# Layer 0 of a two-layer graph kernel: gathers in one row through two three-bank PSUM units, transposes and codes by turns in one bank

## The chip, the cores and the metric

The kernel runs on one core of a Trainium2 chip. TensorE (PE) multiplies and writes PSUM, which has eight banks of 512 fp32 columns in each of 128 partitions; VectorE (DVE), ScalarE (ACT) and SyncE (SP, here it only issues DMAs) work beside it, each through its own instruction queue in program order, and they wait for one another by semaphores. The metric is the device time of one execution in microseconds (us).

## The reference, cut to what matters

Layer 0 takes, for every node, the maximum of the feature rows of its neighbours; layer 1 is a graph attention step, which the change does not touch.

```
def layer0(X, adj):                       # X 8192 x 128, adj 8192 x 8192, about 0.8% ones
    mask = adj != 0
    vals = max over j with mask[i, j] of X[j, :]
    return where(any(mask[i]), vals, 0)
x = layernorm(x + layer0(x, adj))
x = layernorm(x + attention(x, adj, W, a))
```

## The kernel before

Layer 0 turns the masked maximum into matrix products. The 8192 rows of `adj` go in 16 chunks of 512 nodes (`c`), which become the 512 columns of every tile. The 8192 neighbours go in 65 blocks of 127, in 13 groups of 5 (`g`). For each block and each chunk column a *code* is made: TensorE turns the 0/1 block (`transposes`, four 128x128 products into `ps_t`), ScalarE copies it out (`take_transposed`, into `adj_t`), TensorE multiplies it with `rank_w` (`ranks`, into `ps_c`), which numbers the neighbours in a block, and ScalarE copies the result to `code` and, with a Relu, to `first` (`take_code`). VectorE compares `code` with k to get a one-hot selection of each column's k-th neighbour in each of five blocks (`select`, one 128x2560 instruction). TensorE multiplies the features by that selection (`gather`: three bf16 products of 512 columns, because the fp32 features are split into three bf16 parts), and VectorE keeps the running maximum in `best`.

The work is laid out in rows. A row is one pick number k (0 to 4) of one group: 5 blocks are gathered, 15 products. A chunk has 65 rows (`j`), the kernel 1040. In each row TensorE also transposes and ranks one block of the group that comes two groups later, and ScalarE also converts a piece of `adj` three groups ahead (`convert`: a Sign into `adj_b`, and a Relu into `pen_o`, which SP stores for layer 1 and whose end lets SP load the next piece into `adj_i`).

PSUM before: banks 0 to 4 hold the five gathers of a row, drained by VectorE as two pairs (`keep_pair`, L887 to L894, 1024 columns) and a solo (`keep_solo`, L897 to L902, 512 columns); bank 5 holds *extras*, bank 6 codes, bank 7 two halves for transposes. In a row TensorE goes: transposes, pair 0, pair 1, `ranks`, solo. A pair is refilled after its own drain (`pair_kept`).

Where some column has a sixth neighbour in a block, an extra pick follows (`select_first` at L905, `gather_first` at the row's end, `keep_extra` at L911 in the next row behind pair 0). A seventh and later neighbours take further rounds: TensorE waits in `gather_more` for a selection that VectorE makes at L922. How many are needed is only known at run time, so both engines branch on a word that ScalarE packs (`sum_excess` and `make_fields` in row k = 1, `pack_fields` in row k = 3, with a small DMA by SP between).

`keep_extra` before waits for pair 0's own drain, since both update `best[:, 0]`, and after its instruction waits for its own end (`x_maxed`). At k = 0 ScalarE does not write a code before VectorE has finished the last extras of the group whose slot it overwrites (`groups_done`, L945).

The order on each engine is the order in which its functions are called in the loop; nothing reorders it later.

Of the kernel before, what the change touches and what calls it, by code (L numbers as in the profile page):

```python
# [5 lines left out]
P = 128  # L6
# [8 lines left out]
BLOCKS = 5  # L15
# [14 lines left out]
FLOOR = -1.0e38  # L30
NO_LOGIT = -1.0e20
# [4 lines left out]
def resnorm_graph_kernel(nc, x, adj, W, a, out):  # L36
# [16 lines left out]
    RANKS = PICKS - 1  # L53

# [4 lines left out]
    with ctx:  # L59
# [28 lines left out]
        best = sb0("best", [P, BLOCKS, CHUNK], F32)  # L88
# [58 lines left out]
        ps_g, ps_x, ps_c = ps[:, 0:BLOCKS, :], ps[:, 5, :], ps[:, 6, :]  # L147
        ps_t = ps[:, 7, :].bitcast(BF16)
# [35 lines left out]
        pair_done = [sem("pair_done0"), sem("pair_done1")]  # L184
        pair_kept = [sem("pair_kept0"), sem("pair_kept1")]
        solo_done = sem("solo_done")
        solo_kept = sem("solo_kept")
# [78 lines left out]
        def _(sp):  # L266
            for s, credit in ((groups_done, 1), (picks_ready, 1), (pair_kept[0], 1), (pair_kept[1], 1),
                              (solo_kept, 1), (maxima_kept, 1), (x_maxed, 1)):
                sp.sem_inc(s, credit)
# [139 lines left out]
        def _(act):  # L409
# [7 lines left out]
            def convert(m, g, t):  # L417

                act.wait_ge(adj_loaded[t], 16 * (m + 1))
                act.activation(adj_b[:, two_apart[g], t, :, 1:P],  # L420
                               adj_i[:, t, :].rearrange("p (b j) -> p b j", j=BJ),
                               ACT.Sign).then_inc(converted, 1)
                if not isinstance(m, int) or m > 0:
                    act.wait_ge(pen_kept[t], 16 * m)
                act.activation(pen_o[:, t, :], adj_i[:, t, :], ACT.Relu, bias=big[:, 0:1], scale=-BIG  # L425
                               ).then_inc(pen_made, 1)

            def take_transposed(u, j):
                act.wait_ge(t_done, u + 1)
                if not isinstance(u, int) or u > 1:  # L430
                    act.wait_ge(rank_done, u if j == 0 else u - 1)
                act.activation(adj_t[:, j % 2, :], ps_t[:, (j % 2) * CHUNK:(j % 2 + 1) * CHUNK], ACT.Square  # L432
                               ).then_inc(t_out, 1)

            def take_code(u, g, q):
                act.wait_ge(rank_done, u + 1)
                act.activation(code[:, three_apart[g], q, :], ps_c[:, :], ACT.Copy).then_inc(code_ready, 1)  # L437
                act.activation(first[:, three_apart[g], q, :], ps_c[:, :], ACT.Relu, bias=edge[:, 0:1]  # L438
                               ).then_inc(first_ready, 1)
# [33 lines left out]
            for g in range(2):  # L473
                for t in range(TILES):
                    convert(g, g, t)
                for q in range(BLOCKS):
                    take_transposed(g * BLOCKS + q, g * BLOCKS + q)
                    high_part(split)
                    take_code(g * BLOCKS + q, g, q)
                    if split > 0:  # L480
                        middle_part(split - 1)
                    split += 1
            for t in range(TILES):
                convert(2, 2, t)
            for g in range(split, GROUPS):
# [10 lines left out]
            with act.Fori(0, CHUNKS) as c:  # L496
                for g in range(GROUPS):
                    m = c * GROUPS + g
                    ga, gb = (g + 2) % GROUPS, (g + 3) % GROUPS
                    for k in range(PICKS):  # L500
# [8 lines left out]
                        take_code(b + 2 * BLOCKS, ga, k)  # L509
                        if k == 1:  # L510
# [126 lines left out]
        def _(pe):  # L637
            pe.wait_ge(const_ready, 1)

            def transposes(u, m, g, q):  # L640
# [3 lines left out]
                if not isinstance(u, int) or u > 1:  # L644
                    pe.wait_ge(t_out, u if j == 0 else u - 1)
                h = (j % 2) * CHUNK
                for t in range(TILES):
                    last = pe.transpose(ps_t[:, h + t * P:h + (t + 1) * P], adj_b[:, two_apart[g], t, q, :], ident[:, :])  # L648
                last.then_inc(t_done, 1)

            def ranks(u, g, q):
                j = g * BLOCKS + q
                pe.wait_ge(t_out, u + 1)
                if not isinstance(u, int) or u > 0:
                    pe.wait_ge(code_ready, u)
                    pe.wait_ge(first_ready, u)
                pe.matmul(ps_c[:, :], rank_w[:, :], adj_t[:, j % 2, :], start=True, stop=True  # L657
                          ).then_inc(rank_done, 1)
# [46 lines left out]
            with pe.Fori(0, CHUNKS) as c:  # L705
                for g in range(GROUPS):
# [4 lines left out]
                    for k in range(PICKS):  # L711
# [9 lines left out]
                        for p in range(2):  # L721
                            pe.wait_ge(pair_kept[p], b + 1)
                            for q in (2 * p, 2 * p + 1):
                                last = gather(ps_g[:, q, :], g * BLOCKS + q, picked[:, q, :])
                            last.then_inc(pair_done[p], 1)
                        if j > 0:
                            gather_more(*late)
                        ranks(b + 2 * BLOCKS, ga, k)
                        pe.wait_ge(solo_kept, b + 1)
                        gather(ps_g[:, 4, :], g * BLOCKS + 4, picked[:, 4, :]).then_inc(solo_done, 1)  # L730
# [89 lines left out]
        def _(dve):  # L820
# [65 lines left out]
            def keep_pair(b, j, c, p):  # L886
                dve.wait_ge(pair_done[p], b + 1)  # L887
                acc, got = best[:, 2 * p:2 * p + 2, :], ps_g[:, 2 * p:2 * p + 2, :]
                if j == 0:
                    dve.wait_ge(maxima_kept, c + 1)  # L890
                    dve.tensor_copy(acc, got).then_inc(pair_kept[p], 1)
                else:
                    dve.wait_ge(pair_kept[p], b + 1)
                    dve.tensor_tensor(acc, acc, got, ALU.max).then_inc(pair_kept[p], 1)  # L894

            def keep_solo(b, j, c):
                dve.wait_ge(solo_done, b + 1)  # L897
                if j == 0:
                    dve.tensor_copy(best[:, 4, :], ps_g[:, 4, :]).then_inc(solo_kept, 1)
                else:  # L900
                    dve.wait_ge(solo_kept, b + 1)
                    dve.tensor_tensor(best[:, 4, :], best[:, 4, :], ps_g[:, 4, :], ALU.max).then_inc(solo_kept, 1)  # L902
# [12 lines left out]
            def keep_extras(more, slot, q, b):  # L915
                with dve.If(more > 0):
                    rounds = rounds_of(dve, more)
                    base = dve.snap(slots, min_val=1, max_val=MAX_SLOTS)
                    keep_extra(base, b)
                    with dve.If(rounds > 1):  # L920
                        with dve.Fori(1, rounds) as e:
# [3 lines left out]
                            keep_extra(base + e, b)  # L925
                    dve.reg_add(slots, slots, rounds)

            select(0, 0, 1)
            with dve.Fori(0, CHUNKS) as c:
                for g in range(GROUPS):  # L930
# [3 lines left out]
                    for k in range(PICKS):  # L934
                        j = g * BLOCKS + k
                        b = c * CU + j
# [4 lines left out]
                        keep_pair(b, j, c, 0)  # L941
                        if j > 0:
                            keep_extras(*late, b)
# [6 lines left out]
                        keep_pair(b, j, c, 1)  # L950
                        keep_solo(b, j, c)
                        late = (more, three_apart[g], k)
                        if j == CU - 1:
                            keep_extras(*late, b)
# [5 lines left out]
                for p in range(2):  # L960
                    dve.wait_ge(pair_kept[p], (c + 1) * CU + 1)
                dve.tensor_tensor(best[:, 0:2, :], best[:, 0:2, :], best[:, 2:4, :], ALU.max).then_inc(maxima_step, 1)
                dve.wait_ge(maxima_step, 2 * c + 1)
                dve.tensor_tensor(best[:, 0, :], best[:, 0, :], best[:, 1, :], ALU.max).then_inc(maxima_step, 1)
                dve.wait_ge(maxima_step, 2 * c + 2)
                dve.wait_ge(solo_kept, (c + 1) * CU + 1)
                dve.tensor_tensor(nodes[:, bass.ds(c * CHUNK, CHUNK)], best[:, 0, :], best[:, 4, :], ALU.max
# [237 lines left out]
```

## Time and profile before

| | us |
|---|---|
| median of 3 runs | 7085.51 (7084.53 to 7097.02) |
| profiled execution | 7090.82 |
| its span, first to last instruction | 7089.1 |
| busy: TensorE products | 5840.8 |
| busy: VectorE | 6175.2 |
| busy: ScalarE | 4921.4 |

Layer 0's row loop runs from about 94 us to 4654 us of the span. Busy shares are averages over both layers; a product counts as busy for 382 ns although the next may start about 216 ns after it. A timeline line gives start, duration, engine, line of the kernel, operation, tiles and shapes, and in brackets the idle time of that engine just before, with what ended it. VectorE and ScalarE instructions overlap slightly: the next one may start some 0.1 us ahead of the printed end of the last, so their cost is read from start to start.

### The profile page before, as it was taken

How to read it: one execution, taken by the hardware profiler on the slowest of the kernel's cores; microseconds unless marked ns; L12 is line 12 of the kernel's file. 1: busy time of each engine (PE TensorE's matmuls, PEld its weight loads, DVE VectorE, ACT ScalarE, POOL GpSimd, SP SyncE). 2: the span in 40 equal slices, each digit the busy share in tenths (PEclk: the TensorE clock that was granted, in tenths of full speed). 3: DMA queues.
4: the chain of work that ended last, by engine and by line, in shares of the span. 5: the costliest groups of instructions: out<-in, count | busy, mean ns of one | idle time of the engine just before them, and what ended most of it. 6: DMA issues, size and time to landing. Idle time of an engine off the chain costs nothing.

```text
span 7089.1 us, 124937 instructions
## 1 busy us (share of the span) xinstructions
PE 5840.8 (82%) x34583; PEld 3506.3 (49%) x34583; DVE 6175.2 (87%) x7121; ACT 4921.4 (69%) x7980; POOL 5.8 (0%) x34
## 2 busy tenths in 40 slices
PE   4998989989889989999999899964776777777676
PEld 2444434444444444444444344433766667667666
DVE  7988989888889888989999888856899998999987
ACT  6776757766667667767777676634777777777775
POOL 0000000000000000000000000000000000000000
PEclk9999999999999999999999999977888998888998
DMA  3333323333333333333333333312222122221221
GB/s 104 97 96 90 96 76 93 93 87 90 90 88 96 90 88 96 98 91 93 92 97 94 84 93 90 89 39 75 62 62 62 59 62 62 62 62 59 62 62 59
DMA packets 311457, 574.55 MB, mean 81 GB/s; under 512 B 35346, under 2 KB 169190, under 8 KB 310518
## 3 DMA queue, kind: packets, MB, share of 16 engines
q1 hardware_dynamic: 301988, 561.01, 28.4%
q8 instruction: 325, 5.32, 0.3%
q10 hardware_dynamic: 8658, 4.23, 0.3%
q14 instruction: 486, 3.98, 0.2%
HBM read 422.60 MB, written 141.43 MB: 80 GB/s over the span
## 4 chain that ended last, share of the span: by engine, by line
PE 50%; DVE 26%; issue 16%; ACT 5%; DVEq 3%; ACTq 0%; DMA 0%; SPq 0%
PE ps L665 38%; DVE best L894 8%; DVE wts L1053 4%; PE ps L805 3%; DVE wts L1088 3%; DVE best L911 3%; PE ps L657 2%; PE ps L648 2%; DVE wts L1058 2%; PE ps L797 2%; ACT pen L562 2%; ACT wts L556 2%; DVEq L920 1%; DVE wts L1063 1%; DVE best L902 1%
## 5 line engine op out<-in xcount | busy, mean ns | idle before, releaser
L665 PE MATMUL ps<-sel_all,parts 128*128 128x512 bf16 x15600 | 3786.9, 382 | 203.0 <-DVE best L894 178.4
L894 DVE TENSOR_TENSOR best<-best,ps 128x1024 f32<-128x1024 f32 x2048 | 2481.2, 1216 | 174.0 <-PE ps L665 128.6
L665 PEld LDWEIGHTS ps<-sel_all,parts 128*128 128x128 bf16 x15600 | 1464.8, 99 | 1890.9 <-DVE best L894 337.8
L437 ACT ACTIVATE code<-ps 128x512 bf16<-128x512 f32 x1050 | 623.8, 594 | 1243.3 <-PE ps L657 1114.0
L797 PE MATMUL ps<-identf,wts 128*128 128x128 f32 x4096 | 592.9, 296 | 674.3 <-DVE wts L1088 673.1
L805 PE MATMUL ps<-hid,wT 128*128 128x128 f32 x8192 | 1060.7, 288 | 1.8 <-ACT wT L576 1.0
L805 PEld LDWEIGHTS ps<-hid,wT 128*128 128x128 f32 x8192 | 1028.2, 205 | 6.3 <-ACT wT L576 5.9
L797 PEld LDWEIGHTS ps<-identf,wts 128*128 128x128 f32 x4096 | 504.9, 153 | 715.4 <-DVE wts L1088 608.8
L883 DVE TENSOR_SCALAR sel_all<-code,cap_k 128x2560 bf16<-128x2560 bf16 x833 | 734.3, 882 | 142.3 <-DVE best L911 100.4
L576 ACT ACTIVATE wT<-ps 128x1024 f32<-128x1024 f32 x512 | 520.6, 1018 | 324.2 <-PE ps L805 283.5
L438 ACT ACTIVATE sel_all<-ps,edge 128x512 bf16<-128x512 f32 x1050 | 713.4, 679 | 0.0
L432 ACT ACTIVATE adj_t<-ps 128x512 bf16<-128x512 bf16 x1050 | 614.2, 585 | 120.7 <-PE ps L648 120.0
L902 DVE TENSOR_TENSOR best<-best,ps 128x512 f32<-128x512 f32 x1024 | 697.0, 681 | 0.0
L425 ACT ACTIVATE pen_o<-adj_i,big 128x635 bf16<-128x635 int32 x844 | 693.6, 822 | 0.0
L562 ACT ACTIVATE pen<-wts,half 128x2048 bf16<-128x2048 f32 x256 | 512.0, 2000 | 252.4 <-DVE dmax L1063 252.4
L1063 DVE CUSTOM_DVE_ANT_0 wts<-wts,pen 128x2048 f32<-128x2048 f32 x256 | 587.0, 2293 | 65.9 <-DVE wts L1053 48.7
L420 ACT ACTIVATE adj_b<-adj_i 128x635 bf16<-128x635 int32 x844 | 615.5, 729 | 0.0
L1088 DVE SCALAR_TENSOR_TENSOR wts<-wts,col 128x2048 f32<-128x2048 f32 x256 | 601.1, 2349 | 4.6
L569 ACT ACTIVATE wts<-wts,col 128x2048 f32<-128x2048 f32 x256 | 511.1, 1996 | 0.0
L648 PEld LDWEIGHTS ps<-ident,adj_b 128*128 128x128 bf16 x4200 | 325.2, 99 | 365.7 <-issue 102.8
L648 PE MATMUL ps<-ident,adj_b 128*128 128x128 bf16 x4200 | 414.0, 222 | 103.7 <-issue 69.4
L1053 DVE SCALAR_TENSOR_TENSOR wts<-dcol,s_all,dlow 128x2048 f32<-128x2048 f32 x192 | 450.3, 2345 | 0.2 <-DVE dlow L1042 0.2
(134 smaller groups left out, 2814.6 us busy)
## 6 DMA issues: line engine op xcount, KB each, us to landing
adj_i<-in_adj SPq DMA_DIRECT2D x848, 317.5 KB, 3.3
pen_scratch<-pen_o SPq DMA_DIRECT2D x844, 158.8 KB, 3.3
pen<-pen_scratch SPq DMA_DIRECT2D x256, 512.0 KB, 3.8
m_x<-in_x SPq DMA_DIRECT2D x16, 256.0 KB, 2.7
dcol<-d_scratch SPq DMA_DIRECT2D x1, 4096.0 KB, 12.2
out_x<-x_all SPq DMA_DIRECT2D x4, 1024.0 KB, 7.5
x_all<-in_x ACTq DMA_DIRECT2D x13, 280.0 KB, 3.9
counts<-code SPq DMA_DIRECT2D x209, 5.0 KB
```

What stands on the lines that cost most here:

```text
L425: act.activation(pen_o[:, t, :], adj_i[:, t, :], ACT.Relu, bias=big[:, 0:1], scale=-BIG).then_inc(pen_made, 1)
L438: act.activation(first[:, three_apart[g], q, :], ps_c[:, :], ACT.Relu, bias=edge[:, 0:1]).then_inc(first_ready, 1)
L648: last = pe.transpose(ps_t[:, h + t * P:h + (t + 1) * P], adj_b[:, two_apart[g], t, q, :], ident[:, :])
L665: last = pe.matmul(dst, parts[:, part, blk, :], picked, start=(part == 0), stop=(part == 2))
L797: last = pe.transpose(ps[:, 2 * ring[j] + i // 4, (i % 4) * P:(i % 4 + 1) * P], wts[:, par, b * P:(b + 1) * P], identf[:, :])
L805: last = pe.matmul(po[par], wT[:, j % 2, i * P:(i + 1) * P], hid[:, b, :], start=(b == 0), stop=(b == NT - 1))
L883: dve.tensor_scalar(sel[:, k - 1, :, :], code[:, three_apart[g], :, :], cap_k[:, k:k + 1], 128.0 - k, ALU.min, ALU.is_equal).then_inc(sel_ ...
L894: dve.tensor_tensor(acc, acc, got, ALU.max).then_inc(pair_kept[p], 1)
L902: dve.tensor_tensor(best[:, 4, :], best[:, 4, :], ps_g[:, 4, :], ALU.max).then_inc(solo_kept, 1)
L1053: dve.scalar_tensor_tensor(w, dcol[:, piece], s_all[:, bass.ds(t, 1)], dlow[:, piece], ALU.add, ALU.max).then_inc(leaky_ready, 1)
L1063: dve.tensor_tensor_reduce(w, w, pen[:, k % 2, :], 1.0, FLOOR, ALU.subtract, ALU.max, dmax4[:, par, k:k + 1]).then_inc(logit_ready, 1)
L1088: dve.scalar_tensor_tensor(w, w, col[:, par, 4:5], w, ALU.is_ge, ALU.mult).then_inc(thr_done, 1)
```

## The change

The 325 blocks of a chunk (65 rows of 5) are gathered in one running sequence that ignores row ends. It is cut into 107 units of three blocks and a tail of 2, 1 and 1, which go alternately through banks 0 to 2 and banks 3 to 5. VectorE drains a unit with one instruction of 1536 columns (L907, L910 of the changed kernel) into one of two accumulators `best[:, 0]` and `best[:, 1]`; in three successive rows one, two and two units end. A unit is refilled when its drain, two units earlier, is done. Extras go to bank 6 and into an accumulator of their own, `best_x`; `keep_extra` no longer waits for a pair's drain, nor for its own end. Codes and transposes share bank 7, so `transposes` of the next block wait until the code is copied out, and `first` is made from the copied code in SBUF instead of PSUM. `ranks` stands behind the third block of a row instead of the fourth, and `gather_more` still behind the fourth. On ScalarE the `pen_o` Relu is taken out of `convert` (`penalize`) and moved behind `take_code` of the next row. At a chunk's end the two accumulators and `best_x` are merged and `best_x` is reset.

TensorE, row k = 0 in the loop of a chunk, before (L648 transposes, L665 gathers, L657 ranks; ISA and REGISTER_ALU rows compute what the next wait compares with):

```order
L648 MATMUL ps<-ident,adj_b 128x128 x4
L716 ISA
L722 REGISTER_ALU
L665 MATMUL ps<-sel_all,parts 128x512 x12
L653 REGISTER_ALU
L655 REGISTER_ALU
L657 MATMUL ps<-adj_t,rank_w 128x512
L665 MATMUL ps<-sel_all,parts 128x512 x3
```

The same row of the changed kernel (L666 transposes, L679 gathers, L672 ranks):

```order
L666 MATMUL ps<-ident,adj_b 128x128 x4
L730 ISA
L738 ISA
L679 MATMUL ps<-sel_all,parts 128x512 x9
L671 REGISTER_ALU
L672 MATMUL ps<-adj_t,rank_w 128x512
L679 MATMUL ps<-sel_all,parts 128x512 x6
```

The rank product has moved from behind twelve gather products to behind nine.

ScalarE, row k = 1 up to the next row's copy of the transposed block, before (L432 `take_transposed`, L420 and L425 the two parts of `convert`, L437 and L438 `take_code`, L443 and L449 the count word):

```order
L432 ACTIVATE adj_t<-ps 128x512
L420 ACTIVATE adj_b<-adj_i 128x5x127
L425 ACTIVATE pen_o<-adj_i,big 128x635
L437 ACTIVATE code<-ps 128x512
L438 ACTIVATE sel_all<-ps,edge 128x512
L442 ISA
L443 ACTIVATE excess,excess_sum<-counts,edge 5x512
L449 ACTIVATE field<-excess_sum,field_w 5x1
L429 REGISTER_ALU
L432 ACTIVATE adj_t<-ps 128x512
```

The same of the changed kernel (L443, L428, L447, then L436 `penalize`, L451 `take_first`):

```order
L443 ACTIVATE adj_t<-ps 128x512
L428 ACTIVATE adj_b<-adj_i 128x5x127
L447 ACTIVATE code<-ps 128x512
L435 ISA
L436 ACTIVATE pen_o<-adj_i,big 128x635
L451 ACTIVATE sel_all<-code,edge 128x512
L455 ISA
L456 ACTIVATE excess,excess_sum<-counts,edge 5x512
L462 ACTIVATE field<-excess_sum,field_w 5x1
L440 REGISTER_ALU
L443 ACTIVATE adj_t<-ps 128x512
```

The `pen_o` Relu has moved from ahead of the code copy to behind it, so four instead of three longer instructions stand between the code copy and the next L443.

VectorE, the first drain of a row and the extra behind it, before (L894 pair 0, L911 the extra, L912 and L920 the wait for its end and the branch on further rounds):

```order
L894 TENSOR_TENSOR best<-best,ps 128x1024
L916 COMPARE_AND_BRANCH
L910 REGISTER_ALU
L911 TENSOR_TENSOR best<-best,ps 128x512
L912 REGISTER_ALU
L920 ISA
L920 COMPARE_AND_BRANCH
L921 UNCONDITIONAL_BRANCH
```

The same of the changed kernel (L910 a unit, L920 the extra, L927 the branch):

```order
L910 TENSOR_TENSOR best<-best,ps 128x1536
L923 COMPARE_AND_BRANCH
L920 TENSOR_TENSOR best_x<-best_x,ps 128x512
L927 ISA
L927 COMPARE_AND_BRANCH
L928 UNCONDITIONAL_BRANCH
```

The drain is 1536 columns long, and the two register steps of the waits at L910 and L912 are gone.

The diff, cut to its core:

```diff
+    TRIPLE = 3
+    unit_sizes = [TRIPLE] * ((NBLK * PICKS - 4) // TRIPLE) + [2, 1, 1]
+    place_of = [(i, e) for i in range(UNITS) for e in range(unit_sizes[i])]
...
-        ps_g, ps_x, ps_c = ps[:, 0:BLOCKS, :], ps[:, 5, :], ps[:, 6, :]
-        ps_t = ps[:, 7, :].bitcast(BF16)
+        ps_g, ps_x = [ps[:, 0:TRIPLE, :], ps[:, TRIPLE:2 * TRIPLE, :]], ps[:, 6, :]
+        ps_c, ps_t = ps[:, 7, :], ps[:, 7, :].bitcast(BF16)[:, 0:CHUNK]
...
+            def take_first(u, g, q):
+                act.wait_ge(code_ready, u + 1)
+                act.activation(first[:, three_apart[g], q, :], code[:, three_apart[g], q, :], ACT.Relu,
+                               bias=edge[:, 0:1]).then_inc(first_ready, 1)
...
                         take_code(b + 2 * BLOCKS, ga, k)
+                        if k > 0:
+                            penalize(m + 3, gb, k - 1)
+                        take_first(b + 2 * BLOCKS, ga, k)
...
-                if not isinstance(u, int) or u > 1:
-                    pe.wait_ge(t_out, u if j == 0 else u - 1)
+                if not isinstance(u, int) or u > 0:
+                    pe.wait_ge(code_ready, u)
...
+                        for q in range(BLOCKS):
+                            i, e = place_of[j * BLOCKS + q]
+                            if e == 0:
+                                pe.wait_ge(unit_kept[i % 2], c * (UNITS // 2) + i // 2 + 1)
+                            last = gather(ps_g[i % 2][:, e, :], g * BLOCKS + q, picked[:, q, :])
+                            if e == unit_sizes[i] - 1:
+                                last.then_inc(unit_done[i % 2], 1)
+                            if q == 2:
+                                ranks(b + 2 * BLOCKS, ga, k)
+                            if q == 3 and j > 0:
+                                gather_more(*late)
...
-            def keep_extra(nth, b):
+            def keep_extra(nth):
                 dve.wait_ge(x_gathered, nth)
-                dve.wait_ge(pair_kept[0], b + 2)
-                dve.tensor_tensor(best[:, 0, :], best[:, 0, :], ps_x[:, :], ALU.max).then_inc(x_maxed, 1)
-                dve.wait_ge(x_maxed, nth + 1)
+                dve.wait_ge(x_maxed, nth)
                 carry(dve)
+                dve.tensor_tensor(best_x[:, :], best_x[:, :], ps_x[:, :], ALU.max).then_inc(x_maxed, 1)
```

## Rows read from the trace of the kernel before

**Rows 1.** The page's first line: span and instructions.

```profile
span 7089.1 us, 124937 instructions
```

**Rows 2.** Groups by line and shape, 94 to 4654 us: busy, mean ns, idle before.

```profile
L894 DVE TENSOR_TENSOR best<-best,ps 128x1024 f32<-128x1024 f32 x2048 | 2481.2, 1216 | 174.0 <-PE ps L665 128.6 <-DVE best L911 22.7 <-issue 13.2
...
L425 ACT ACTIVATE pen_o<-adj_i,big 128x635 bf16<-128x635 int32 x832 | 683.9, 822 | 0.0
...
L905 DVE TENSOR_SCALAR sel_x<-code,cap_k 128x512 bf16<-128x512 bf16 x253 | 87.9, 347 | 3.2 <-issue 3.2
```

**Rows 3.** Waits, 94 to 4654 us: total us, times, longest us.

```profile
PE ps L665 <- DVE best L894: 178.4, 190, 1.7
PE ps L665 <- DVE sel_x L922: 129.6, 67, 2.4
...
ACT code L437 <- DVEq L945: 122.7, 47, 7.8
...
DVE sel_all L883 <- DVE best L911: 100.4, 147, 1.0
```

**Rows 4.** Timeline, one row without an extra: start us, us, engine, instruction.

```profile
2065.90 0.39 PE L648 MATMUL ps<-ident,adj_b 128*128 128x128 bf16 x4
...
2066.13 2.75 PE L665 MATMUL ps<-sel_all,parts 128*128 128x512 bf16 x12
...
2068.72 0.38 PE L657 MATMUL ps<-adj_t,rank_w 128*128 128x512 bf16 x1
...
2069.58 0.39 PE L648 MATMUL ps<-ident,adj_b 128*128 128x128 bf16 x4
...
2070.69 0.68 DVE L902 TENSOR_TENSOR best<-best,ps 128x512 f32<-128x512 f32 x1
...
2071.30 1.22 DVE L894 TENSOR_TENSOR best<-best,ps 128x1024 f32<-128x1024 f32 x1
...
2072.44 0.88 DVE L883 TENSOR_SCALAR sel_all<-code,cap_k 128x2560 bf16<-128x2560 bf16 x1
```

**Rows 5.** Timeline, a row of k = 0 with one extra.

```profile
423.24 2.75 PE L665 MATMUL ps<-sel_all,parts 128*128 128x512 bf16 x12
...
424.73 1.22 DVE L894 TENSOR_TENSOR best<-best,ps 128x1024 f32<-128x1024 f32 x1 [0.58 <-PE ps L665]
...
425.99 0.69 DVE L911 TENSOR_TENSOR best<-best,ps 128x512 f32<-128x512 f32 x1
...
427.37 0.60 ACT L437 ACTIVATE code<-ps 128x512 bf16<-128x512 f32 x1 [2.00 <-DVEq L945]
427.44 0.89 DVE L883 TENSOR_SCALAR sel_all<-code,cap_k 128x2560 bf16<-128x2560 bf16 x1 [0.76 <-DVE best L911]
...
428.24 1.22 DVE L894 TENSOR_TENSOR best<-best,ps 128x1024 f32<-128x1024 f32 x1
...
429.51 1.47 PE L665 MATMUL ps<-sel_all,parts 128*128 128x512 bf16 x6 [1.14 <-DVE best L894]
```

**Rows 6.** Timeline, ScalarE from a code of k = 1 to the next row.

```profile
2072.81 0.60 ACT L437 ACTIVATE code<-ps 128x512 bf16<-128x512 f32 x1 [0.62 <-PE ps L657]
...
2073.26 0.39 PE L648 MATMUL ps<-ident,adj_b 128*128 128x128 bf16 x4
2073.30 0.68 ACT L438 ACTIVATE sel_all<-ps,edge 128x512 bf16<-128x512 f32 x1
...
2073.87 0.70 ACT L443 ACTIVATE excess<-counts,edge 5x512 bf16<-5x512 bf16 x1
...
2075.08 0.57 ACT L432 ACTIVATE adj_t<-ps 128x512 bf16<-128x512 bf16 x1
```

**Rows 7.** Timeline, one further round of an extra.

```profile
1072.11 0.41 DVE L922 TENSOR_SCALAR sel_x<-code,cap_k,code_k 128x512 bf16<-128x512 bf16 x1 [0.66 <-DVE best L911]
...
1074.79 0.41 DVE L922 TENSOR_SCALAR sel_x<-code,cap_k,code_k 128x512 bf16<-128x512 bf16 x1 [0.59 <-DVE best L911]
```

**Rows 8.** Timeline, the first drain of a chunk.

```profile
377.91 1.23 DVE L891 COPY best<-ps 128x1024 f32<-128x1024 f32 x1 [3.64 <-issue]
```

More of the change, by code:

```diff
@@ L30 @@
 FLOOR = -1.0e38
+LEAST = -3.4028234663852886e38
 NO_LOGIT = -1.0e20
@@ L53, in resnorm_graph_kernel @@
     RANKS = PICKS - 1
+    TRIPLE = 3
+    unit_sizes = [TRIPLE] * ((NBLK * PICKS - 4) // TRIPLE) + [2, 1, 1]
+    UNITS = len(unit_sizes)
+    assert sum(unit_sizes) == NBLK * PICKS and UNITS % 2 == 0
+    place_of = [(i, e) for i in range(UNITS) for e in range(unit_sizes[i])]
+    ends_in = [[i for n, (i, e) in enumerate(place_of) if n // BLOCKS == j and e == unit_sizes[i] - 1]
+               for j in range(NBLK)]
     d_dram = nc.dram_tensor("d_scratch", (1, N), F32, kind="Internal").ap()
@@ L653, in ranks @@
                 pe.wait_ge(t_out, u + 1)
[L654 to L658, printed above, removed]
+                pe.matmul(ps_c, rank_w[:, :], adj_t[:, j % 2, :], start=True, stop=True).then_inc(rank_done, 1)
             slots = pe.alloc_register("pe_slots")
@@ L949, in _ @@
                             select(m + 1, (g + 1) % GROUPS, 1)
-                        keep_pair(b, j, c, 1)
-                        keep_solo(b, j, c)
+                        for i in ends_in[j][1:]:
+                            keep_unit(i, c)
                         late = (more, three_apart[g], k)
                         if j == CU - 1:
-                            keep_extras(*late, b)
+                            keep_extras(*late)
                             dve.sem_inc(groups_done, 1)
@@ L959, in _ @@
                                 select_first(three_apart[g], k + 1)
[L960 to L967, printed above, removed]
+                for par in range(2):
+                    dve.wait_ge(unit_kept[par], (c + 1) * (UNITS // 2) + 1)
+                both = best[:, 0, :, :]
+                dve.tensor_tensor(both, both, best[:, 1, :, :], ALU.max).then_inc(maxima_step, 1)
+                dve.wait_ge(maxima_step, 4 * c + 2)
+                dve.tensor_tensor(best[:, 0, 2, :], best[:, 0, 2, :], best_x[:, :], ALU.max).then_inc(maxima_step, 1)
+                dve.tensor_tensor(best[:, 0, 0, :], best[:, 0, 0, :], best[:, 0, 1, :], ALU.max
+                                  ).then_inc(maxima_step, 1)
+                dve.wait_ge(maxima_step, 4 * c + 3)
+                dve.memset(best_x[:, :], LEAST).then_inc(maxima_step, 1)
+                dve.wait_ge(maxima_step, 4 * c + 5)
+                dve.tensor_tensor(nodes[:, bass.ds(c * CHUNK, CHUNK)], best[:, 0, 0, :], best[:, 0, 2, :], ALU.max
                                   ).then_inc(maxima_kept, 1)
```

72 lines of the change are left out of this document (28 added, 44 removed).

## The prediction

> **What bounds the kernel now.** I looked first at the groups by line, to see which instructions the change touches [rows 2], then at the waits inside layer 0 [rows 3], and last at three stretches of the timeline: a row without extras, a row with one, and the ScalarE work around k = 1 [rows 4 to 6].
>
> In a row without an extra TensorE never stops. From one set of transposes to the next it takes 69.58 - 65.90 = 3.68 us [rows 4], which is 16 products of 512 columns at (68.72 - 66.13) / 12 = 0.216 us each, plus 0.23 us of transposes. So a gathered block costs 0.65 us. The change leaves those products as they are, and where TensorE does not wait, cheaper VectorE work buys nothing.
>
> VectorE is nearly as full. Read from start to start, a 1024-column drain costs 1.14 us and a 512-column one 0.61 [rows 4], and a select costs 0.80 [rows 5]. A row with a select is 2 x 1.14 + 0.61 + 0.80 = 3.69 us, TensorE's own time; only the fifth row, k = 3, has no select and leaves 0.8 us to catch up.
>
> What can be gained lies at the extras, of which there are 253 (one short select each) [rows 2]. There the drain starts at 424.73, the extra at 425.99 (it waits for the drain's end), the select only at 427.44, and the second pair is free at 429.46; TensorE stood 1.14 us for it [rows 5]. Over the loop TensorE waits 178.4 us in 190 such places, and 129.6 us in 67 further rounds [rows 3]. A wait takes some 0.17 us more of the product stream than its printed idle time, since a product counts 382 ns against 216: that makes 211 and 141 us. These two are the pool from which the change can draw.
>
> **The change part by part.**
>
> *Unit drain.* The trace has no 1536-column drain. From 512 to 1024 columns the duration grows by 1.216 - 0.68 = 0.535 us [rows 2, 4]; once more gives 1.75 us, and start to start 1.14 + 0.53 = 1.67. The bounds are 1.70 and 1.83 (one and a half times 1.216); I take 1.75, the straight line. Per row that is 5/3 x 1.67 = 2.78 us against 2.89, only 0.11 us less.
>
> *The room a drain has.* This decides about stalls. A pair before is filled in 1.29 us and has 3.68 - 1.29 = 2.39 us before its refill; its handshake is 0.20 us from the last product slot to the drain (423.24 + 1.29 to 424.73), 1.22 us of drain, and 0.05 us to TensorE (429.46 to 429.51) [rows 5], in all 1.47. The spare is 0.92 us. A unit of three has 0.20 + 1.75 + 0.05 = 2.00 us of handshake, and is refilled after the other unit is filled: 9 products and one or both of the rank product and the transposes, 2.16 or 2.38 us. The spare shrinks to 0.17 or 0.39 us.
>
> *Quiet rows.* I walked three rows (five units), in us from the first unit's arrival. It is drained to 1.67, the select behind it ends at 2.47. The second arrives at 2.38, is drained from 2.47 to 4.14, its select ends at 4.94. The third arrives at 4.54 and starts 0.40 late against a spare of 0.17: TensorE loses 0.23. The fourth and fifth catch up. A row without a select softens this, so I take 0.16 in three rows: 55 us in 1040 rows, bounds 0 and 0.23 / 3 x 1040 = 80. Before, this loss was none.
>
> *Extras.* The same walk for the kernel before gives 1.17 us of stall for one extra (VectorE spends 1.25 to the drain's end and 1.45 to the select), and the trace has 1.14 [rows 5]; so I trust it. After the change the extra waits for nothing of its own engine: VectorE pays 0.61 for it, and the register steps run beside it. One such walk: a unit with an extra behind it is drained to 1.67, the extra ends at 2.28, the select at 3.08; the next unit came at 2.16 and is 0.92 late against 0.39 of spare, so TensorE stands 0.53. Through the three kinds of rows, with the short select and less the quiet loss, the stall is 0.40, 0.52 and 0.60, mean 0.51. So of 211 us some 211 x 0.51 / 1.17 = 92 stay: 119 us gained, bounds 70 (all at the dearest, with 0.2 more) and 165 (half of the 92 fades).
>
> *A rule on these waits.* The row shows 147 selects that started late behind an extra, 100.4 us in all, 0.68 each [rows 3]. The Trainium skill (VectorE: DVE Perf Modes, section "The DRAIN you can't avoid") says that a VectorE instruction starts only when the pipeline is empty anyway, and that a semaphore after each instruction costs nothing extra. By that rule the waits that are taken away were free; the trace speaks against it, since instructions without a wait between them start before the printed end of the last [rows 4]. What it would give is a rival below.
>
> *Further rounds.* A round takes 74.79 - 72.11 = 2.68 us [rows 7]. Without the wait for its own end VectorE starts the next selection 0.6 us earlier; the first wait of a row shrinks less, as the drain is longer. I take 0.53 us less for each of 67: 36 us gained, bounds 0 and 67 x 0.7 = 47.
>
> *Codes and transposes in one bank.* Measured from the transposes' start S, the rank product now comes at S + 0.23 + 9 x 0.216 = S + 2.17; the copy of the code starts 0.42 later (it does at 72.81, and the rank product starts a block and a product ahead of the transposes at 73.26, so at 72.39 [rows 6]), takes 0.60 and is done at S + 3.2. The next transposes want it at S + 3.68: 0.45 us to spare in a plain row, no cost.
>
> *ScalarE at k = 1.* Here the moved Relu tells. Before, ScalarE reaches the next copy of the transposed block 75.08 - 72.81 = 2.27 us after the code [rows 6]. With the Relu between, 0.822 less 0.1 of overlap [rows 2], it is 3.0 us. From S + 2.59 that is S + 5.59, or 1.91 us into the next row; with 0.57 of copy and the semaphore the rank product of k = 2 can start at 2.55, and TensorE is there at 2.17. Stall 0.38 us in each of 208 groups, 80 us if nothing else holds TensorE. Before, the copy came at 75.08 - 73.26 = 1.82 [rows 6], but the rank product stood three products later, so nothing waited. An extra or a drain that holds TensorE there hides it; about a quarter of rows have an extra, so I take 50 us, bounds 0 and 80. VectorE uses these pauses to catch up: of the 147 us of quiet and extra stalls I take a quarter off, 37 us.
>
> *The count word.* SP sends it behind the second piece's store, which now waits for a Relu a row later. ScalarE reads it at the end of row k = 3, one row later still; walked, it lands about 1.2 us early. No cost; if that margin is gone, each microsecond of delay beyond it costs 208 us.
>
> *The code at k = 0.* ScalarE's wait for VectorE (122.7 us, 47 times [rows 3]) was free, as TensorE went on. Now TensorE's next transposes stand behind it, and behind them every gather. In the stretch shown the code came 427.37 - 424.73 = 2.64 us after the drain's start [rows 5]; without the two waits it should be about 1.1 after a drain's start. With one or two blocks and a rank product left to hide it, I take 0.3 us in 50 groups, 15 us; bounds 0 and 90 (1.8 us in 50).
>
> *Chunk ends.* VectorE drains 2, 1 and 1 blocks, merges 1536 columns instead of 1024 and does two more short steps: 1.9 us later at its loop end, where 3.64 us of instruction fetch follow [rows 8]. TensorE has one block more of room (0.65). 16 x 1.2 = 19 us, bounds 0 and 35.
>
> **Sum** against the profiled execution of 7090.82 us (span 7089.1 [rows 1]): -119 - 36 + 55 + 50 - 37 + 15 + 19 = -53, so 7038. The profiled run lies 5.3 us over the median of 7085.5, so the forecast is 7032 us, 0.75% faster.
>
> **The rivals.**
>
> *A. The long drain eats its room: slower.* Place: every refill of a three-bank unit. If the drain takes 1.83 us, spare falls to 0.08 and 0.30; the same walk gives 0.48 us in three rows instead of 0.23, and 0.2 more per extra: +60 + 50 us, so about 7140. With 53 us to lose it decides from about 1.79 us. For it: two buffers with 0.17 us of spare; against it: the straight line of two drain lengths.
>
> *B. The waits removed were free: slower.* By mechanism: the extra still costs VectorE 1.45 us, nearly all of 0.7 us more stands as stall at 253 extras with the share that stall now (190 in 253), +133, and the rounds' 36 us don't come: about 7200. That is what the rule named above would give. The 0.68 us behind each extra [rows 3] speak against it.
>
> *C. The stalls fade: faster by more.* The pauses at extras, at k = 1 and in quiet rows are the same ones, shared, and drains catch up: no quiet loss, 25 us at k = 1, half of the 92 gone. 7032 - 18 - 25 - 46 gives about 6945.
>
> *D. Gains and new waits cancel:* within 0.2% of 7085.5, about 7071 to 7100. The terms are 155 us of gain against 102 net of new waits, so a third off the gain does it.
>
> **How the numbers follow.** Forecast (6960 to 7071) 0.46, A 0.18, B 0.06, C 0.18, D 0.12. A difference under 0.2% (14 us) can't be told from none here. Faster is forecast and C, 0.64; same 0.12; slower 0.24. The range takes in C and A and leaves out B and the far ends: 6930 to 7140.
>
> **What would show it.** Right: the drain at 1.75 us; selects no longer late behind extras; TensorE's waits for drains down to about 100 to 140 us but more in number; a new wait of the rank product for ScalarE of about 0.3 us at k = 2 in most groups. Wrong: a drain above 1.79 us; transposes that wait for the code copy in plain rows; a late count word; waits for drains above 211 us.

## The result

The changed kernel takes 7082.35 us (median of 20 runs, 7078.02 to 7088.2), the kernel before 7093.67 us (20 runs). The ratio is 0.9984, with an interval of 0.9977 to 0.9990: 0.16% faster, which lies within what the text above calls no difference. 7032 us and 0.75% were forecast, so the direction and the range held and the size did not.

The profile after, the first lines of the page and three groups of layer 0 (94 to 4654 us of the span, busy us, mean ns, idle before):

```profile
span 7080.0 us, 119926 instructions
## 1 busy us (share of the span) xinstructions
PE 5850.6 (83%) x34094; PEld 3489.1 (49%) x34583; DVE 6110.2 (86%) x5794; ACT 5012.0 (71%) x7980; POOL 5.8 (0%) x34
```

```profile
L910 DVE TENSOR_TENSOR best<-best,ps 128x1536 f32<-128x1536 f32 x1680 | 2935.9, 1752 | 389.4 <-PE ps L679 358.9 <-remote 12.3
...
L898 DVE TENSOR_SCALAR sel_all<-code,cap_k 128x2560 bf16<-128x2560 bf16 x833 | 733.9, 881 | 0.2
...
L913 DVE TENSOR_SCALAR sel_x<-code,cap_k 128x512 bf16<-128x512 bf16 x254 | 88.6, 349 | 3.8 <-issue 3.8
```

The drain of three banks takes 1752 ns, the straight line of [rows 2]. Selects no longer stand late behind extras: 0.2 us of idle time where [rows 3] had 100.4. VectorE now idles more ahead of drains (389.4 us, 358.9 of them for TensorE, where [rows 2] had 174.0 and 128.6), so VectorE did become lighter, but TensorE did not become much faster. TensorE's waits tell why. Layer 0 of the changed kernel (total us, times, longest us):

```profile
ACT code L447 <- DVEq L953: 105.5, 81, 5.9
PEld ps L672 <- ACT adj_t L443: 89.5, 144, 0.9
PE ps L679 <- DVE sel_x L929: 85.7, 67, 2.2
...
PE ps L679 <- DVE best L910: 78.5, 132, 2.9
...
PE ps L666 <- issue: 133.6, 87, 12.0
...
PE ps L679 <- issue: 27.2, 45, 1.2
```

and the two lines of the same view of the kernel before that have no counterpart above:

```profile
PE ps L648 <- issue: 69.4, 29, 12.0
...
PE ps L665 <- issue: 5.9, 15, 0.4
```

Waits for drains fell from 178.4 us in 190 places [rows 3] to 78.5 in 132, those for further rounds from 129.6 to 85.7. In their place stand a wait of the rank product for ScalarE (L672, 89.5 us as its weight load sees it) and waits put down to "issue": 133.6 us in 87 places ahead of the transposes, where there were 69.4 in 29, and 27.2 ahead of extras, where there were 5.9. "Issue" means that the engine waited for nothing that the profile shows. By their places in the trace, the waits ahead of the transposes are of three kinds. One of 12 us stands at the loop's start in both kernels. The 15 places where one chunk follows another have 52 us before and 82 after, and the starts of other groups some 5 us in 13 places before and 39 in 71 after. One of the last kind looks like this, at the change from one group to the next (timeline, start us, us):

```profile
308.34 0.38 PE L672 MATMUL ps<-adj_t,rank_w 128*128 128x512 bf16 x1
...
308.55 1.46 PE L679 MATMUL ps<-sel_all,parts 128*128 128x512 bf16 x6
308.75 0.60 ACT L447 ACTIVATE code<-ps 128x512 bf16<-128x512 f32 x1 [1.31 <-PE ps L672]
...
309.05 0.47 PEld L679 LDWEIGHTS ps<-sel_all,parts 128*128 128x128 bf16 x3 [0.18 <-DVE best L910]
...
310.56 0.24 PEld L666 LDWEIGHTS ps<-ident,adj_b 128*128 128x128 bf16 x4 [1.05 <-issue]
310.60 0.38 PE L666 MATMUL ps<-ident,adj_b 128*128 128x128 bf16 x4 [0.58 <-issue]
```

The code copy, for which these transposes have to wait, ends at 309.35, and the last product's slot at 308.55 + 6 x 0.216 = 309.85. Yet the transposes start at 310.60, 0.75 us later. Between stands the group's count word, which TensorE's sequencer reads into a register there: the load alone takes a median of 0.31 us, 208 times, and in its first case the step that ends the read begins 0.8 us after the load does. In the stretch shown the load starts at 309.67 and that step at 310.25.

```profile
L262 PEldq TENSOR_LOAD <-picks x208: 296/307/624, 96.3 to 4611.9; - x104
...
L262 PEldq SEQ_ASSERT  x208: 18/18/24, 97.1 to 4612.5; - x104
```

The queue does not wait for the word itself: in all 208 cases ScalarE had written it at least 1.4 us before the load.

My theory after this reading had three parts. The waits removed at the extras bring all of the gain. The three-bank drain takes most of it back by its thin room. And the word's read and the moved Relu take back the rest. Its rivals were that the bank shared by codes and transposes is what TensorE waits for at a group's start, that the longer drains bring the gain, and that the removed waits were free.

### The profile page after: what moved, and what is told of

Same layout as the page of the kernel before. It is cut to its first block, busy times and chain, and to the rows that moved or that the text cites. A ratio compares the mean times of both kernels' runs of the same rounds, so it can differ in the third digit from the quotient of the medians.

```text
span 7080.0 us, 119926 instructions
## 1 busy us (share of the span) xinstructions
PE 5850.6 (83%) x34094; PEld 3489.1 (49%) x34583; DVE 6110.2 (86%) x5794; ACT 5012.0 (71%) x7980; POOL 5.8 (0%) x34
## 4 chain that ended last, share of the span: by engine, by line
PE 49%; DVE 20%; issue 19%; ACT 8%; DVEq 2%; ACTq 0%; DMA 0%; SPq 0%; another core or an unknown queue 0%
PE ps L679 37%; DVE best L910 5%; DVE wts L1065 4%; PE ps L820 3%; DVE wts L1100 3%; PE ps L666 3%; PE ps L672 3%; DVE wts L1070 2%; ACT pen L581 2%; PE ps L812 2%; ACT wts L575 2%; DVE best_x L920 1%; ACT pen_o L436 1%; DVE sel_all L898 1%; ACT excess L456 1%
## 5 line engine op out<-in xcount | busy, mean ns | idle before, releaser
L679 PE MATMUL ps<-sel_all,parts 128*128 128x512 bf16 x15120 | 3699.3, 382 | 108.6 <-DVE best L910 78.5
L910 DVE TENSOR_TENSOR best<-best,ps 128x1536 f32<-128x1536 f32 x1728 | 2975.9, 1727 | 395.1 <-PE ps L679 364.6
L679 PEld LDWEIGHTS ps<-sel_all,parts 128*128 128x128 bf16 x15600 | 1464.3, 98 | 1763.0 <-DVE best L910 290.8
L447 ACT ACTIVATE code<-ps 128x512 bf16<-128x512 f32 x1050 | 623.8, 594 | 876.4 <-PE ps L672 767.7
L443 ACT ACTIVATE adj_t<-ps 128x512 bf16<-128x512 bf16 x1050 | 612.2, 583 | 380.3 <-PE ps L666 366.3
L451 ACT ACTIVATE sel_all<-code,edge 128x512 bf16<-128x512 bf16 x1050 | 747.8, 712 | 7.0
L436 ACT ACTIVATE pen_o<-adj_i,big 128x635 bf16<-128x635 int32 x844 | 689.1, 816 | 0.0
L428 ACT ACTIVATE adj_b<-adj_i 128x635 bf16<-128x635 int32 x844 | 609.3, 722 | 0.0
L666 PE MATMUL ps<-ident,adj_b 128*128 128x128 bf16 x4200 | 413.0, 222 | 180.5 <-issue 133.6
L666 PEld LDWEIGHTS ps<-ident,adj_b 128*128 128x128 bf16 x4200 | 314.1, 99 | 467.8 <-issue 208.3
L672 PE MATMUL ps<-adj_t,rank_w 128*128 128x512 bf16 x1049 | 403.2, 384 | 34.6 <-ACT adj_t L443 32.9
```

Of the source, the lines that this page charges most:

```text
L447: act.activation(code[:, three_apart[g], q, :], ps_c, ACT.Copy).then_inc(code_ready, 1)
L451: act.activation(first[:, three_apart[g], q, :], code[:, three_apart[g], q, :], ACT.Relu, bias=edge[:, 0:1]).then_inc(first_ready, 1)
L666: last = pe.transpose(ps_t[:, t * P:(t + 1) * P], adj_b[:, two_apart[g], t, q, :], ident[:, :])
L679: last = pe.matmul(dst, parts[:, part, blk, :], picked, start=(part == 0), stop=(part == 2))
L910: dve.tensor_tensor(acc, acc, got, ALU.max).then_inc(unit_kept[par], 1)
```

## The experiments

All times are medians; each run was compared with the kernel before on the same chip, which took 7089.6 to 7090.6 us there. The changed kernel is taken at its 7082 us; since the kernel before took 7093.67 us beside it, differences from it are good to some 3 us. Waits are those between 94 and 4654 us of the span.

**The extras' part of the change alone, on the kernel before.** Two pairs and a solo, banks and ScalarE's order stay. The diff is cut to its core; `best_x` is also reset and merged at a chunk's end.

```diff
-                dve.wait_ge(pair_kept[0], b + 2)
-                dve.tensor_tensor(best[:, 0, :], best[:, 0, :], ps_x[:, :], ALU.max).then_inc(x_maxed, 1)
-                dve.wait_ge(x_maxed, nth + 1)
+                dve.wait_ge(x_maxed, nth)
                 carry(dve)
+                dve.tensor_tensor(best_x[:, :], best_x[:, :], ps_x[:, :], ALU.max).then_inc(x_maxed, 1)
```

> The kernel before, with the extras' part of the change alone: an accumulator of their own (best_x), no wait for pair 0's drain and none for their own end; two pairs and a solo, the two transposing halves and ScalarE's order stay as they were. Theory (the gain of the change is the waits of the extras, the three-bank units only cost): the second pair is freed about 0.8 us earlier behind an extra, TensorE's wait for drains falls from 178 us to 40 to 80 us and its wait for further rounds from 130 to about 85 us, and the time falls by 130 to 190 us, to 6900 to 6965 us. Rival (the gain of the change is the longer drain with fewer instructions): the time stays within 30 us of the kernel before. Rival by the rule that a VectorE instruction empties the pipeline anyway: the same, within 10 us of the kernel before.

Measured: 6853.64 us, ratio 0.9663 (0.9650 to 0.9677), 237 us below the kernel before and more than the theory gave. Its waits, and the first drain, the extra and the select of a row with an extra:

```profile
PE ps L667 <- DVE sel_x L923: 75.5, 67, 1.8
...
PE ps L667 <- DVE best L896: 28.3, 145, 0.5
```

```profile
411.38 1.22 DVE L896 TENSOR_TENSOR best<-best,ps 128x1024 f32<-128x1024 f32 x1 [0.58 <-PE ps L667]
...
412.52 0.68 DVE L914 TENSOR_TENSOR best_x<-best_x,ps 128x512 f32<-128x512 f32 x1
...
413.12 0.88 DVE L885 TENSOR_SCALAR sel_all<-code,cap_k 128x2560 bf16<-128x2560 bf16 x1
```

From the drain's start the select follows after 1.74 us, where [rows 5] have 427.44 - 424.73 = 2.71. The queue's own steps in the two traces show what was held back. Before, the extra ends at 426.68, and only behind that come the register and branch steps of the further rounds, from 426.71 to 427.34. Here the same steps run from 411.56 to 412.41, beside the drain. A wait for an own end with only the next instruction behind it costs far less: in the merge at a chunk's end of the kernel before (L962, L964) the next instruction starts 0.03 us behind the end, 16 times. Without a wait it starts some 0.08 us ahead of the printed end.

The wait for drains is down from 178.4 to 28.3 us. So the gain does not need the three-bank units; without them it is twenty times as large. This version beats both kernels.

**The changed kernel with the extra's own wait put back.**

```diff
                 dve.tensor_tensor(best_x[:, :], best_x[:, :], ps_x[:, :], ALU.max).then_inc(x_maxed, 1)
+                dve.wait_ge(x_maxed, nth + 1)
+                carry(dve)
```

> The changed kernel, with one edit: behind each extra VectorE waits again for that extra's own end before it goes on. Theory (the wait holds back the sequencer's branch steps, some 0.65 us per extra, and in the thin room of a three-bank unit most of it becomes a stall of TensorE): selects stand 0.65 us late behind extras, TensorE's wait for drains rises by 80 to 140 us, that for further rounds by 25 to 40 us, and the time is 7180 to 7260 us. Rival (by the rule that a semaphore behind a VectorE instruction costs nothing extra): within 10 us of 7082.

Measured: 7329.63 us, ratio 1.0337 (1.0323 to 1.0351): 247 us above the changed kernel. Its waits, up to 4654 us of the span (layer 0 ends at about 4890 us in this run):

```profile
PE ps L679 <- DVE best L910: 170.2, 185, 3.4
...
PE ps L679 <- DVE sel_x L931: 124.3, 62, 3.1
DVE sel_all L898 <- DVE best_x L920: 123.5, 188, 1.0
```

The late selects are back (123.5 us in 188 places, 0.66 each), and with them waits of TensorE close to those of before. The Trainium skill (VectorE: DVE Perf Modes, section "The DRAIN you can't avoid") says of eight copies in a row that a semaphore behind each VectorE instruction costs nothing extra; here, where branch steps of the sequencer follow the wait, it costs 247 us. With the run before this makes a square: the waits are worth 237 us with pairs, where two were taken out, and the one put back 247 with units of three, and all else in the change costs 7082 - 6854 = 228 without the wait and 7330 - 7090 = 240 with it.

**Which of the two waits.** The kernel before, extras in an accumulator of their own and no wait for the drain, but with the wait for their own end (the two lines above added to the first experiment).

> The kernel before with extras in an accumulator of their own and without the wait for pair 0's drain, but with the wait for the extra's own end kept. It tells which of the two waits is worth the 237 us that both gave. By the timeline of before the wait for the end, with the branch steps behind it, stands 0.65 us and the wait for the drain 0.12 us in each of 253 extras. Theory (the end wait is the main part): 7040 to 7075 us, 15 to 50 us below the kernel before. Rival (the drain wait, which also keeps the branch steps from running beside the drain, is worth as much): 6930 to 6990 us.

Measured: 7089.76 us, ratio 1.0000 (0.9991 to 1.0009). Beside the wait for the own end, the wait for pair 0's drain is worth nothing that can be measured. This run differs from the first one by the wait for the own end alone, so that one is worth the 237 us. Its rows are nearly those of before:

```profile
PE ps L667 <- DVE best L896: 165.1, 200, 1.5
...
DVE sel_all L885 <- DVE best_x L914: 96.8, 147, 1.0
```

**The changed kernel with short drains.** All units but the first of each accumulator in a chunk are drained without their third block, whose maximum is left out.

```diff
-                par, size, nth = i % 2, unit_sizes[i], i // 2
+                par, nth = i % 2, i // 2
+                size = unit_sizes[i] if nth == 0 else min(unit_sizes[i], 2)
```

> The changed kernel, with its drains shortened: only the first unit of each accumulator in a chunk is drained whole, all others by their first two blocks (1024 columns), so the third block's maximum is left out. Nothing else is changed. A drain takes 1.22 instead of 1.75 us. Theory (the room of a three-bank unit is what costs): TensorE's wait for drains falls from 78.5 us (and the weight loads' from 290.8) to under a quarter, the waits for further rounds fall by 15 to 30 us, the count word's wait shrinks too, as the late units release earlier, and the time falls by 90 to 160 us, to 6920 to 6990 us. Rival (the pauses come from the word's read, ScalarE's order and the chunk ends, not from the drain's length): the time falls by less than 40 us, to above 7040 us.

Measured: 6917.74 us, ratio 0.9755 (0.9741 to 0.9768), 165 us below the changed kernel and a little more than expected. So of the 228 us that the change costs beside the waits, up to 165 go with the length of the drain.

```profile
PE ps L666 <- issue: 104.2, 45, 12.1
...
PE ps L679 <- DVE sel_x L930: 60.4, 67, 1.7
...
PE ps L679 <- DVE best L911: 24.9, 20, 2.9
```

TensorE's waits for drains and further rounds shrink, and the one ahead of the transposes too (45 places instead of 87), although nothing was done at a group's start. My reading is that a unit that comes free late holds TensorE's sequencer late, and that what the sequencer has to do next then stands bare. One wait does not shrink: that of the rank product for ScalarE grows from 89.5 to 114.4 us. The run shortens every drain and so lightens VectorE as well; how much of the 165 us is the room of a unit and how much VectorE's load, it does not tell apart.

**The word's read, moved to the row before.** In the changed kernel the next group's word is read in row k = 4, ahead of the last unit that begins there.

```diff
+                            if k == PICKS - 1 and g + 1 < GROUPS and q == starts[-1]:
+                                pe.wait_ge(picks_ready, m + 3)
+                                coming = read_picks(pe, three_apart[g + 1])
                             if e == 0:
                                 pe.wait_ge(unit_kept[i % 2], c * (UNITS // 2) + i // 2 + 1)
```

> The changed kernel, with one edit: TensorE reads the count word of the next group inside row k = 4, ahead of the last unit that begins in that row, instead of at the group's start. Theory (at a group's start TensorE's sequencer needs about 1.0 us for this read, and the new waits on the three-bank units late in row k = 4 keep it from running ahead, so the read stands bare): the wait of the transposes that the changed kernel has put down to issue (133.6 us in 87 places) falls to the 60 to 80 us of the chunk ends, and the time falls by 50 to 70 us, to 7010 to 7035 us. Rival (those transposes wait for the code copy in the shared bank, or for VectorE's release of the code slot behind it): the read is not what is waited for, the wait stays above 120 us and the time within 10 us of 7082.

Measured: 7103.11 us, ratio 1.0017 (1.0008 to 1.0026), 21 us above the changed kernel. As a way to save time it failed, and the time fits neither side. The rows tell what happened:

```profile
PE ps L666 <- issue: 91.6, 16, 12.1
...
PE ps L679 <- issue: 72.5, 131, 1.1
```

The wait ahead of the transposes went (16 places are left: the loop's start and the 15 changes of chunk), and 86 new ones came up ahead of the gathers (131 against 45). At the group starts the wait went along with the read, so it is the read, not the shared bank. Just ahead of a wait for a unit there is no cover for it either.

**The word's read, moved into its own row.** The word is needed only at the end of row k = 0, so it is read there behind the first whole unit.

```diff
+                            if k == 0 and q == (1 if j % TRIPLE == 2 else 2):
+                                pe.wait_ge(picks_ready, m + 2)
+                                word = read_picks(pe, three_apart[g])
                             if q == 2:
                                 ranks(b + 2 * BLOCKS, ga, k)
```

> The changed kernel, with one edit: TensorE reads a group's count word inside row k = 0, behind the products of the first whole unit there, instead of ahead of the row. Theory (the read costs its sequencer about 1.0 us and is hidden only where a long run of products without a wait has just been issued): the wait of the transposes put down to issue falls from 133.6 us to 60 to 95 us, no other wait of TensorE grows by more than 15 us, and the time falls by 45 to 75 us, to 7010 to 7040 us. Rival (TensorE's sequencer has no lead anywhere in this kernel, so that the read stands bare wherever it is put): the wait moves to the gathers, and the time is 7070 to 7110 us.

Measured: 7028.99 us, ratio 0.9911 (0.9898 to 0.9925), 53 us below the changed kernel. Nothing took the wait's place:

```profile
PE ps L679 <- DVE best L911: 84.4, 143, 2.9
PE ps L666 <- issue: 64.9, 15, 5.0
...
PE ps L679 <- issue: 26.3, 43, 1.0
```

**The Relu back ahead of the code copy.**

```diff
                             convert(m + 3, gb, k)
+                            penalize(m + 3, gb, k)
...
-                        if k > 0:
-                            penalize(m + 3, gb, k - 1)
```

> The changed kernel, with one edit: the Relu that makes pen_o is put back ahead of the code copy, in the row of its convert, as in the kernel before. Theory (the moved Relu makes ScalarE late at k = 2, where the rank product waits for it 0.38 us in some 130 groups): the rank product's wait for ScalarE goes to nearly nothing, and the time falls by 35 to 65 us, to 7015 to 7045 us; the code copy then starts at most 0.5 us later at k = 2, which the two blocks behind it hide. Rival (those pauses only replace pauses that TensorE would have had at a drain anyway): the rank product's wait goes, the wait for drains grows by as much, and the time stays within 10 us of 7082.

Measured: 7046.37 us, ratio 0.9935 (0.9922 to 0.9949), 36 us below the changed kernel. In the changed kernel the copy of the transposed block comes late at k = 2 and the rank product waits; with the Relu back the wait is a fifth. First the changed kernel's timeline, then the waits of this run:

```profile
415.60 0.57 ACT L443 ACTIVATE adj_t<-ps 128x512 bf16<-128x512 bf16 x1
...
416.22 0.39 PE L672 MATMUL ps<-adj_t,rank_w 128*128 128x512 bf16 x1 [0.23 <-ACT adj_t L443]
```

```profile
PE ps L678 <- DVE best L909: 87.2, 156, 2.9
...
PEld ps L671 <- ACT adj_t L443: 18.5, 85, 0.5
```

The weight load's wait is down from 89.5 to 18.5 us, and only 9 us more is waited for drains: these were pauses of their own.

**Both repairs together**, the word in its row and the Relu back.

> The changed kernel, with two edits: the count word is read inside row k = 0, and the Relu that makes pen_o stands ahead of the code copy again. If the two waits are independent, the gains add up: 36 us for the Relu and 45 to 75 us for the word, 6970 to 7005 us. If they are the same pauses (TensorE waits once for whatever is late), the time is that of the better one alone, 7015 to 7045 us. In both cases it stays far above the kernel before with the extras' part alone (6854 us), if the three-bank drain itself costs.

Measured: 7003.84 us, ratio 0.9875 (0.9860 to 0.9890), 78 us below the changed kernel, where 53 + 36 = 89 would be the sum. They are nearly independent. 150 us are still missing to the 6854 us of the extras alone.

**The word in its row, with the extras' part alone.**

> The kernel before with the extras' part of the change (as in the run that has it alone, 6854 us), and TensorE's count word read inside row k = 0, behind four gathered blocks, instead of ahead of the row. With two pairs and a solo TensorE's sequencer has a lead at most group starts already (about 13 us of waits in 21 groups), so theory: 5 to 15 us less than 6854, 6839 to 6849 us. Rival (the read in the row stands bare in front of the rank product): 6855 to 6880 us.

Measured: 6858.93 us, ratio 0.9674 (0.9661 to 0.9687), on the rival's side. With pairs and a solo the read was covered already and moving it wins nothing.

## Why the prediction was right and wrong

*What bounds the kernel.* Right: TensorE is the bound, and the extras' stalls are the pool.

*The drain* was put at 1.75 us and takes 1.752. Rival A, which needed more than 1.79, is out as it was priced. But its worry was sound: the run with short drains is 165 us faster.

*The waits at the extras* were right in kind: they cost what the rows showed, and rival B, by which they were free, is out by 237 us in one layout and 247 in the other. The prediction never priced them alone. It set 1.17 us of stall per extra before against 0.51 after and called the 119 us between a gain. That is a difference of two larger terms: 237 us from the wait for the own end, and the loss through thin room. Of the two waits it counted, one alone matters.

*Quiet rows, extras and rounds, taken together,* came out near the sum. By the same count as in the prediction (0.17 us added per wait), waits for drains fell from 211 to 78.5 + 132 x 0.17 = 101 us, 110 gained, where -119 + 55 - 37 = -101 was forecast; rounds fell from 141 to 97, 44 gained, where 36 was. What each of the three terms in the 101 gave is not shown, and the sign "more in number" did not come: 132 places instead of 190.

*ScalarE at k = 1.* 50 us forecast within 0 to 80, 36 measured; by the same count the stall in the timeline is 0.23 + 0.17 = 0.40 us, where 0.38 was walked, and 85 of 208 groups have one.

*The code at k = 0* was put at 15 us. Transposes that wait for the code copy cost next to nothing in the changed kernel, 2.9 us in 6 places; with the extra's own wait put back it is 48.3 us in 41. In plain rows the shared bank cost nothing, as forecast.

*The count word is the step that failed.* The prediction put it at "no cost", because the word lands about 1.2 us early. It does land early. But that prices only the word's arrival, and TensorE's own sequencer still has to read it at each group's start, and that costs 53 us by the run that moves the read into its row. In the kernel before the sequencer was ahead of the products at most group starts, so the read hardly showed there: of the 69.4 us in 29 places all but some 5 us are chunk ends and the loop's start, and I left the read out of the list. Why the lead is gone is my reading of the short drains' run: the new waits on units come free just in time. The extras' 27.2 us of "issue" look like the same loss, which was not tried.

*Chunk ends* were put at 19 us, bounds 0 and 35, and were not tried by themselves, but the traces have them. I take the time from one row's transposes to the next, less 3.68 us and less 0.65 for each gather of an extra, and sum it over the last row of each chunk and the first two of the next. It is 110 us before, 156 in the changed kernel, and 144 with the word's read in its row. So chunk ends cost 33 us besides the read. The place is not quite the forecast's, which had VectorE late at its loop end. At the first of them TensorE stands 5.67 us ahead of the transposes instead of 3.24, and the time goes into the branch at the end of TensorE's loop (first before, then after):

```profile
373.17 0.40 PE L648 MATMUL ps<-ident,adj_b 128*128 128x128 bf16 x4 [3.24 <-issue]
...
L705 PEldq COMPARE_BRANCH  x16: 76/3544/3985, 368.7 to 4646.9; - x16
```

```profile
378.61 0.60 PE L666 MATMUL ps<-ident,adj_b 128*128 128x128 bf16 x4 [5.67 <-issue]
...
L719 PEldq COMPARE_BRANCH  x16: 76/4392/4847, 373.0 to 4638.2; - x16
```

This branch takes a median of 3.54 us before and 4.39 after. Before, it starts at 368.7, ahead of the last product of the chunk, whose slot ends at 369.77. After, it starts at 373.0, behind that slot (372.77), since the last short units have to wait for their drains (the waits of 0.34 and 1.10 us ahead of the last two blocks). Why the branch itself takes longer is not shown.

*The sum.* With measured terms it is -110 - 44 + 53 + 36 + (27.2 - 5.9) + 33, some -11, and -11 were measured. That it closes so well is partly luck, as the terms come from different runs and overlap a little (53 + 36 gave 78 together). It was luck too that the direction came out as forecast: 11 us are left of gains and losses of some 150 each. Rival D (gains and new waits cancel, 0.12) described the outcome, with the word's read as the wait that it lacked; forecast and rival C were too light on what a second set of waits does to a sequencer.

## What to carry to other kernels

When a change removes waits and lengthens a buffer's turn in one stroke, price and run the two apart: here they were -237 us and about +230, and the small net hid a version more than 3% faster than either kernel. Two buffers need room for their drain plus both handshakes within the other's fill; by the prediction's sums units of three had 0.17 to 0.39 us to spare where pairs had 0.92. What a queue does besides, register reads and branches, was hidden while it ran ahead of its engine (moving the read with pairs and a solo changed the time by 5 us) and cost 53 us where it did not. So before adding waits look for what stands behind each, and put such a read behind a long run of instructions without one.

## What the runs showed of the hardware that was not expected

A wait of VectorE for the end of its own instruction of 0.69 us, with register and branch steps behind it, lets the next instruction start 0.66 us behind the end; without the wait it starts 0.08 us ahead of it. That is 0.74 us more, and 0.74 x 320 (253 extras and 67 rounds) = 237 us, close to the 237 and 247 us that the wait was worth. So in sum nearly all of the delay reached the time, in both layouts. Without such steps behind it a wait of this kind left 0.03 us.

TensorE's read of one word into a register, some 0.6 us of its queue from the load to the last step (309.67 to 310.27), left TensorE without products for 0.75 us in the stretch shown, and moving it changed the time by +21 or -53 us, by place alone. The branch at the end of TensorE's loop took 3.54 us (median of 16) in one kernel and 4.39 in the other.
